# A four-layer graph network on one core: the uncovered edges' pass moved into the engines' programs, side work of the first node stage redistributed, and the second layer's marks compared against a row in PSUM

## Chip, cores and metric

The kernel runs on 1 core of one Trainium2 chip. The metric is device time in microseconds of one execution. Engines are named as in the profile: PE (matmul), PEld (its weight load), DVE (vector), ACT (scalar), POOL (gpsimd), SP (the queue that issues most DMAs).

## What is computed

Four residual graph layers over N = 6250 nodes of 64 features and E = 200000 edges, sorted by target `dst`:

```
h = relu(layernorm(x));  x = x + L(h)          for L = L0, L1, L2, L3
L0: k = sigmoid(relu([h[dst],h[src]] @ cw1 + cb1) @ cw2 + cb2);  sum_dst k * sin(ph[src]-ph[dst]) + freqs, then a small MLP
L1: gelu(gelu([h[src],h[dst],edge_attr] @ W_m1 + b) @ W_m2 + b), summed over dst, then a small MLP
L2: twice: sum_dst dinv[src]*edge_weight*dinv[dst] * (h @ W)[src], batch norm
L3: twice: sum_dst norm * (h[src] @ W1 + h[src]*h[dst] @ W2) + h @ W1
```

## The kernel before

**Tiling.** Nodes stand in NT = 49 tiles of 128; node stages work through them in NCH = 13 chunks of 512 columns. Edges stand in NG = 392 groups of J = 4 tiles of 128. Since edges are sorted by target, the targets of a group lie in a window of WIN = 64 nodes that starts at the group's `base`; the sum over targets is a matmul against a one-hot of 64 columns, added into `m.E` at the base.

**Stages.** Each stage is a block with one program per engine. `Stage.close` (L246 to L249) clears the stage's semaphores one after the other on POOL and then has all engines meet. In order: setup; `layer0_nodes`; `layer0_edges`; `layer0_out`; `layer1_nodes`; `layer1_edges`; `layer1_out`; twice (`layer2_in`, `weighted_sums`, `leftover_sums`, `layer2_out`); twice (`layer3_in`, `stored_sums`, `leftover_sums`, `layer3_out`).

**`layer1_edges`.** One loop over the 392 groups; each engine handles a group at a lag of its own. POOL issues four indirect DMAs a group (`gather_program`, L578: 128 source rows each) into one of four row buffers. PE waits for them in L1531 (transposes with `identity`), which ends the group's first product; DVE's next group starts with L1556 (one-hot of targets, from a row that SP loads), which waits for L1531 of two groups earlier. DVE then makes the one-hots L602, L1565 and L1567, which read the row of ids `ids` in PSUM, and in the first 41 of 49 turns of eight groups four marks (L1573): `mark = (iota16[0:width] == column of the edge)`, 343, 490 or 441 wide by stretch, float16 row in SBUF to bf16 in SBUF. PE multiplies them in L1494 into incidence pieces, which are stored for the third and fourth layers. 704 marks are 343 wide, 352 are 490 wide, 256 are 441 wide.

**Sums of the later layers.** `weighted_sums` (layer 2) and `stored_sums` (layer 3) load the stored incidence, multiply it with the node table on PE (L1843, L2316) and add the result window by window into `m.E` on DVE (L1883, L2382), DVE one batch behind PE. Groups that the stored incidence doesn't cover at all ("late groups") are gathered and multiplied beside it (L578, L1850, L2338). DVE reads the window starts into registers first (`window_bases`, L623: 12 or 16 tile starts at once, and 1 or 2 group starts).

**`leftover_sums`.** After each of the four sums a separate pass takes two groups per turn for edges that no window covered. Turn counts come from the data at run time (`inner` is 1 or NG / 2, `outer` 1 or more); for this input both are 1, so a pass is one turn: ACT copies ids (L2411), POOL gathers 8 tiles (L2419), PE multiplies (L2429), DVE adds (L2451); then, in a second stage, DVE moves all windows on (L2462, L2463). Both stages end in `Stage.close`.

**`layer0_nodes`.** PE's chunk loop makes hidden layers (L804), gate products `ab` (L809) and phases `ph` (L825); ACT stores and applies tanh and relu (L438, L776, L778); DVE waits for the window loads, makes targets relative (L480 to L484), and then per chunk adds biases (L735 from `ab`, L739 from `ph`), reduces the sine's argument (L463 to L467) and does one part of the columns of the weighted marks (`WeightedColumns.part`). After the loop DVE stores the columns in 16 bit (`keep`, L686, L687), splits gate terms in three bf16 parts (L753, L755), and splits the edge weights (`degree_weights`, L697 to L701). POOL zeroes 4 rows of `m.B` once all phases are there (L762), and `m.E` (L765). ACT takes the sine of each chunk (L784) and copies what PE transposes (L835) back (L793, L794); its first copy waits for `keep`. SP stores tables (L853, L857).

## Time and profile before

| | us |
|---|---|
| median of 3 runs (6716.19 to 6729.53) | 6719.29 |
| the profiled execution, as the runs are timed | 6720.69 |
| its span in the trace | 6718.9 |
| `layer1_edges`, first gather to the last window moved on | 2354 to 4399 |
| `layer0_nodes` | 57 to 183 |

Per engine over the span: PE 5202.3 us busy (77%), DVE 4366.8 (65%), POOL 4367.0 (65%), ACT 2158.6 (32%). A timeline row reads: start, length, engine, line, operation, output <- input, count, and in brackets the idle time ahead of it with what ended it.

### The profile page before, as it was taken

How to read it: one execution, taken by the hardware profiler on the slowest of the kernel's cores; microseconds unless marked ns; L12 is line 12 of the kernel's file. 1: busy time of each engine (PE TensorE's matmuls, PEld its weight loads, DVE VectorE, ACT ScalarE, POOL GpSimd, SP SyncE). 2: the span in 40 equal slices, each digit the busy share in tenths (PEclk: the TensorE clock that was granted, in tenths of full speed). 3: DMA queues.
4: the chain of work that ended last, by engine and by line, in shares of the span. 5: the costliest groups of instructions: out<-in, count | busy, mean ns of one | idle time of the engine just before them, and what ended most of it. 6: DMA issues, size and time to landing. Idle time of an engine off the chain costs nothing. (4 is left out here: it accounts for less than half of the span.)

```text
span 6718.9 us, 171421 instructions
## 1 busy us (share of the span) xinstructions
PE 5202.3 (77%) x50340; PEld 4007.4 (60%) x50340; DVE 4366.8 (65%) x14512; ACT 2158.6 (32%) x7206; POOL 4367.0 (65%) x4479
## 2 busy tenths in 40 slices
PE   5788899978788688888888888866764677388686
PEld 3677777755555355655556666546763677277475
DVE  7888888888899556666666665445434543555555
ACT  2333444444454133334445553232211221100100
POOL 0677777777777077777777777727752775077374
PEclk9999999677788599999999998878886888699798
DMA  2555555666666234344444554337882788288585
GB/s 69 150 152 154 160 168 173 184 196 199 208 226 222 66 104 107 107 107 119 119 128 142 157 159 112 76 105 264 308 325 98 270 302 319 85 317 284 179 302 158
DMA packets 491056, 1189.12 MB, mean 177 GB/s; under 512 B 224848, under 2 KB 259022, under 8 KB 461780
## 3 DMA queue, kind: packets, MB, share of 16 engines
q1 hardware_dynamic: 282778, 678.93, 29.3%
q0 software_dynamic: 167936, 262.17, 17.0%
q10 hardware_dynamic: 40032, 244.07, 9.3%
q8 instruction: 172, 2.82, 0.2%
q14 instruction: 138, 1.13, 0.0%
HBM read 916.33 MB, written 265.18 MB: 176 GB/s over the span
## 5 line engine op out<-in xcount | busy, mean ns | idle before, releaser
L578 POOL DMA_INDIRECT node_arrays<-tab,gather_ids x3920 | 3814.6, 973 | 1426.1 <-issue 1139.6
L1000 PE MATMUL bank<-node_arrays 128*128 128x147 bf16 (+5 forms) x3528 | 705.0, 376 | 257.6 <-ACT node_arrays L952 253.0
L1843 PE MATMUL bank<-node_arrays 128*64 128x72 f32 (+3 forms) x13720 | 683.8, 267 | 110.4 <-DMA node_arrays<-inc 110.4
L1531 PEld LDWEIGHTS bank<-identity,node_arrays 128*80 128x80 f32 x3136 | 391.1, 162 | 582.1 <-DMA node_arrays<-tab,gather_ids 503.0
L1843 PEld LDWEIGHTS bank<-node_arrays 128*64 128x64 f32 x13720 | 659.8, 160 | 117.0 <-DMA node_arrays<-inc 113.4
L1556 DVE TENSOR_SCALAR node_arrays<-node_arrays,window_node_ids 64x512 f32<-64x512 int32 x392 | 202.6, 517 | 777.2 <-PE bank L1531 422.7
L1013 PE MATMUL bank<-onehot,node_arrays 128*128 128x64 f32 x3136 | 663.0, 381 | 45.5 <-ACT onehot L966 40.8
L1531 PE MATMUL bank<-identity,node_arrays 128*80 128x128 f32 x3136 | 465.4, 296 | 267.9 <-DMA node_arrays<-tab,gather_ids 266.9
L1000 PEld LDWEIGHTS bank<-node_arrays 128*128 128x128 bf16 x3528 | 411.0, 132 | 435.3 <-ACT node_arrays L952 248.3
L1013 PEld LDWEIGHTS bank<-onehot,node_arrays 128*128 128x128 f32 x3136 | 596.5, 284 | 92.8 <-ACT onehot L966 59.0
L1036 DVE SCALAR_TENSOR_TENSOR node_arrays<-bank,near_tile_columns 128x384 bf16<-128x384 f32 x1176 | 648.4, 602 | 3.4
L578 POOL DMA_INDIRECT edge_weights<-tab,gather_ids x512 | 483.1, 943 | 257.2 <-issue 142.9
L1883 DVE TENSOR_TENSOR node_arrays<-node_arrays,bank 128x3 f32 (+4 forms) x2352 | 376.3, 160 | 347.8 <-PE bank L1843 120.8
L1453 ACT CAST node_arrays<-bank 128x343 bf16<-128x343 f32 (+2 forms) x896 | 452.8, 540 | 17.4 <-PE bank L1494 14.9
L1517 PE MATMUL bank<-w_w_m,node_arrays 96*128 96x64 f32 x3136 | 455.4, 291 | 3.7 <-ACT node_arrays L1475 0.7
L966 ACT ACTIVATE onehot<-node_arrays,gates 128x64 f32<-128x64 bf16 x1568 | 417.4, 343 | 120.6 <-ACT node_arrays L952 114.3
L1528 PE MATMUL bank<-node_arrays 96*80 96x512 f32 x784 | 424.5, 624 | 35.3 <-DMA node_arrays<-in_ea_T 35.1
L971 ACT ACTIVATE gates<-gate_inputs,w_cb 128x4 f32<-128x4 f32 x392 | 116.6, 297 | 1005.9 <-DVE gate_inputs L1076 992.1
L2316 PE MATMUL bank<-node_arrays 128*128 128x224 bf16 (+2 forms) x3332 | 350.8, 267 | 108.6 <-DVE node_arrays L2382 67.5
L1517 PEld LDWEIGHTS bank<-w_w_m,node_arrays 96*128 96x128 f32 x3136 | 400.5, 200 | 35.6 <-ACT node_arrays L1475 9.6
L2382 DVE TENSOR_TENSOR node_arrays<-node_arrays,bank 128x7 f32 (+2 forms) x1792 | 293.1, 164 | 165.9 <-issue 51.8
L2316 PEld LDWEIGHTS bank<-node_arrays 128*128 128x128 bf16 x3332 | 300.1, 102 | 153.4 <-DVE node_arrays L2382 54.1
(274 smaller groups left out, 8109.1 us busy)
## 6 DMA issues: line engine op xcount, KB each, us to landing
node_arrays<-inc SPq DMA_DIRECT2D x52, 2352.0 KB
node_arrays<-inc SPq DMA_DIRECT2D x60, 1764.0 KB
node_arrays<-in_dst_rows SPq DMA_DIRECT2D x784, 128.0 KB
node_arrays<-tab,gather_ids POOLq DMA_INDIRECT x3936
inc<-node_arrays ACTq DMA_DIRECT2D x36, 1176.0 KB
node_arrays<-inc SPq DMA_DIRECT2D x28, 1400.0 KB
node_arrays<-inc SPq DMA_DIRECT2D x28, 1344.0 KB
node_arrays<-inc SPq DMA_DIRECT2D x12, 2940.0 KB
```

What stands on the lines that cost most here:

```text
L578: nc.gpsimd.indirect_dma_start(rows[:, u * J + j, :], None, table, bass.IndirectOffsetOnAxis(ap=m.idx[:, u, j:j + 1], axis=0)).then_inc(ga ...
L966: last = nc.scalar.activation(m.onehot[:, g.b, j, :], oh1[:, g.b, j, :], ACT.Copy, scale=m.kgate[:, g.b, j:j + 1])
L1000: last = nc.tensor.matmul(build_banks[j][:, 0:g.stretch.width], scaled[g.b][:, j, k, :], mark[:, g.b, j, 0:g.stretch.width], start=(k == 0 ...
L1013: last = nc.tensor.matmul(m.ps[2 + g.b][:, 0:WIN], rows[:, g.u * J + j, 0:2 * D], m.onehot[:, g.b, j, :], start=(j == 0), stop=(j == J - 1))
L1036: nc.vector.scalar_tensor_tensor(out=scaled[g.b][:, j], in0=bc(ids.unsqueeze(1), [P, 3, P]), scalar=lo[:, j:j + 1], in1=bc(near_w[:, g.hal ...
L1453: kept.inc(nc.scalar.copy(unit(g, g.half, g.u * s.per_group + j), build_banks[j % 2][:, 0:s.width].rearrange("p (t c) -> p t c", c=s.win)))
L1517: last = nc.tensor.matmul(m.ps[2 + g.b][:, j * D:(j + 1) * D], m1[:, g.b, j * P:(j + 1) * P], w["w_m2"][:], start=True, stop=True)
L1528: nc.tensor.matmul(z, left[:, g.b, :], right[:, g.b, :], start=True, stop=False)
L1531: last = nc.tensor.matmul(z[:, j * P:(j + 1) * P], rows[:, g.u * J + j, :], m.ident[:], start=False, stop=(j == J - 1))
L1843: last = nc.tensor.matmul(out, buf.table[:, t, :], inc[:, :, t, :], start=(t < 2), stop=(t >= NT - 2))
L1883: add = nc.vector.tensor_tensor(m.E[:, at], m.E[:, at], m.ps[2 + old.h][:, k * win:(k + 1) * win], ALU.add)
L2316: last = nc.tensor.matmul(out, buf.table[:, t, 0:2 * D], inc[part][:, :, k, :], start=(t == 0), stop=(t == NT - 1), skip_group_check=True)
```

## The change

1. The pass over uncovered edges moves into the programs of `weighted_sums` and `stored_sums`. A class `Leftovers` gives POOL, PE and DVE a nested loop of their own with run-time counts, one group per turn (`inner` is 1 or NG). POOL's loop stands at the end of its program; PE's after the matmuls of the last batch; DVE's ahead of the additions of the last batch. DVE now copies the ids (formerly ACT), moves on only the group at hand, and the two stages of `leftover_sums` are gone. Each of the four sums gets six more semaphores, and the kept ones are seven instead of six.
2. `layer0_nodes`: the windows' work moves from ahead of DVE's chunk loop into chunks 2 and 3, later column parts one or more chunks on; the subtractions of the weights' split go into chunks 9 and 11 on DVE, its copies, and `keep`, to ACT; POOL's zeroing of 4 rows is cut into one memset per chunk; of `m.E` POOL zeroes the second half and ACT the first.
3. `layer1_edges`: PSUM bank 6 holds the whole id row (490 float32) and the marks are compared with it instead of with the float16 row in SBUF.

```diff
+        self.left_rows, self.left_onehot = (self.marks[:, split + 2 * k * J * WIN:split + 2 * (k + 1) * J * WIN].bitcast(
+            F32).rearrange("p (j w) -> p j w", j=J) for k in range(2))
+        self.idx = sb("gather_ids", [P, SLOTS + 1, J], I32)
-        self.idx = sb("gather_ids", [P, SLOTS, J], I32)
...
-            step(nc.vector.tensor_scalar(inner, beyond, float(NG // 2 - 1), 1.0, ALU.mult, ALU.add))
+            step(nc.vector.tensor_scalar(inner, beyond, float(NG - 1), 1.0, ALU.mult, ALU.add))
...
     def part(self, nc, v, step, c, landed, base_in):
+            v.wait_ge(landed, 48)
+            v.wait_ge(base_in, 16)
+            step(nc.vector.tensor_copy(m.dstrel[:], m.dstrel[:].bitcast(I32)))
+            step(nc.vector.tensor_tensor(self.combo, rel[:, dense], self.base, ALU.subtract))
+        if c == 3:
+            step(nc.vector.tensor_tensor(m.dstrel[:], m.dstrel[:], bc(m.bases.unsqueeze(2), [P, NG, J]), ALU.subtract))
+            step(nc.vector.tensor_scalar(m.nodeid[:], m.bases[0:WIN, :], m.iotap[0:WIN, :], None, ALU.add))
...
-    def keep(self, nc, step):
-        step(nc.vector.tensor_copy(self.kept_lo, self.lo))
-        return nc.vector.tensor_copy(self.kept_combo, self.combo)
-assert len(STEPS) == 6 and NCH >= 8
-def degree_weights(nc, m, step):
-    rest = m.F[:, NW // 4:NW // 4 + NG * J]
-    step(nc.vector.memset(m.dw[:, :, 3:4], 1.0))
-    step(nc.vector.tensor_copy(rest, m.ew[:]))
-    for k in range(3):
-        step(nc.vector.tensor_copy(m.dw[:, :, k], rest))
-        step(nc.vector.tensor_tensor(rest, rest, m.dw[:, :, k], ALU.subtract))
+    def keep(self, nc):
+        nc.scalar.copy(self.kept_lo, self.lo)
+        return nc.scalar.copy(self.kept_combo, self.combo)
...
@@ layer0_nodes @@
             step = Chain(v, dve)
             step(nc.vector.tensor_scalar(w["b_ph"][0:D, :], w["b_ph"][0:D, :], PI / 2, None, ALU.add))
-            v.wait_ge(base_in, 16)
-            finish_windows(nc, m, v, step, landed, lambda: columns.relative(nc, step))
+            nc.vector.memset(m.dw[:, :, 3:4], 1.0).then_inc(dw_set, 1)
             sine_step = Chain(v, sine)
             for c in range(NCH):
                 lo, n = chunk(c)
...
                 v.wait_ge(phd, c + 1)
                 reduced_sine(nc, sine_step, Q[:, lo:lo + n], turns[:, 0:n]).then_inc(args, 1)
                 v.wait_ge(args, c + 1)
-                if rest := columns.part(nc, step, c):
+                if rest := columns.part(nc, v, step, c, landed, base_in):
                     rest.then_inc(rest_set, 1)
-            v.wait_ge(ln.stored, NCH)
+                if c in (9, 11):
+                    k = (c - 9) // 2
+                    v.wait_ge(dw_set, 2 + k)
+                    nc.vector.tensor_tensor(columns.rest, columns.rest if k else m.ew[:], m.dw[:, :, k],
+                                            ALU.subtract).then_inc(dw_rest, 1)
             v.wait_ge(ab, NCH)
-            columns.keep(nc, step).then_inc(columns_kept, 1)
             for _, tiles in HALVES:
                 left = ab3[:, tiles, D:P]
                 for k in range(3):
...
                     if k < 2:
                         step(nc.vector.tensor_tensor(left, left, to, ALU.subtract))
                 v.sem_inc(parts_set, 1)
-            degree_weights(nc, m, step)
+            v.wait_ge(dw_set, 4)
         @block.gpsimd
         def _(pool):
-            pool.wait_ge(ph, NCH)
-            nc.gpsimd.memset(m.B[0:4, :], 0.0).then_inc(zeroed, 1)
+            for c in range(NCH):
+                lo, n = chunk(c)
+                pool.wait_ge(ph, c + 1)
+                nc.gpsimd.memset(m.B[0:4, lo:lo + n if c + 1 < NCH else NW], 0.0).then_inc(zeroed, 1)
             pool.wait_ge(gate_out, 32)
             pool.wait_ge(parts_set, 2)
-            nc.gpsimd.memset(m.E, 0.0).then_inc(zeroed, 1)
-            pool.wait_ge(zeroed, 2)
+            nc.gpsimd.memset(m.E[:, HALVES[0][1].stop * P:], 0.0).then_inc(zeroed, 1)
+            pool.wait_ge(zeroed, NCH + 1)
         @block.scalar
         def _(act):
...
                                      bias=w["b_pf"][0:D, :]).then_inc(upd, 1)
                 nc.scalar.activation(T1[D:P, lo:lo + n], m.ps[2 + c % 2][D:P, 0:n], ACT.Relu,
                                      bias=w["b_pf"][D:P, :]).then_inc(upd, 1)
+                if c in (2, 10):
+                    if c == 10:
+                        act.wait_ge(dw_rest, 1)
+                    nc.scalar.copy(m.dw[:, :, c // 10], m.ew[:] if c == 2 else columns.rest).then_inc(dw_set, 1)
+            act.wait_ge(rest_set, 1)
+            columns.keep(nc).then_inc(columns_kept, 1)
+            act.wait_ge(dw_rest, 2)
+            nc.scalar.copy(m.dw[:, :, 2], columns.rest).then_inc(dw_set, 1)
             for c in range(NCH + 1):
                 if c < NCH:
                     lo, n = chunk(c)
...
                     act.wait_ge(tn, c)
                     if c == 1:
                         act.wait_ge(columns_kept, 1)
+                        act.wait_ge(dw_set, 4)
                         act.wait_ge(rest_out, 16)
                     turned = m.ps[6 + (c - 1) % 2][:, 0:n].rearrange("p (t f) -> p t f", f=P)
                     nc.scalar.copy(qn3[:, t:t + k, 0:D], turned[:, :, D:P])
                     nc.scalar.activation(qn3[:, t:t + k, D:P], turned[:, :, 0:D], ACT.Identity,
                                          scale=-1.0).then_inc(tnd, 1)
+            act.wait_ge(gate_out, 32)
+            act.wait_ge(parts_set, 1)
+            n = HALVES[0][1].stop * P
+            nc.scalar.copy(m.E[:, 0:n], bc(m.iota[:, 0:1], [P, n])).then_inc(first_zeroed, 1)
+            act.wait_ge(first_zeroed, 1)
         @block.tensor
         def _(pe):
...
@@ layer1_edges @@
-    ids = m.ps[6][:, 0:P]
+    columns = m.ps[6][:, 0:WIDEST]
+    ids = columns[:, 0:P]
...
-            step(nc.vector.tensor_copy(ids, m.iota[:, 0:P]))
+            step(nc.vector.tensor_copy(columns, m.iota16[:]))
...
-                                last = nc.vector.tensor_scalar(mark[:, g.b, j, 0:width], m.iota16[:, 0:width],
+                                last = nc.vector.tensor_scalar(mark[:, g.b, j, 0:width], columns[:, 0:width],
                                                                m.near[:, 0, at_j:at_j + 1], None, ALU.is_equal)
...
+def all_landed(pool, gathered, groups, slots):
+    for u in range(slots):
+        pool.wait_ge(gathered[u], 16 * J * len(range(u, groups, slots)))
+class Leftovers:
+    def __init__(self, nc, m, st, table, inner, outer, weights=None):
+        self.nc, self.m, self.table, self.inner, self.outer, self.weights = nc, m, table, inner, outer, weights
+        self.gathered = m.gathered[SLOTS]
+        self.ids_set, self.plain, self.marked, self.rows_in, self.seg, self.moved = (st.sem("left_" + n) for n in (
+            "ids_set", "plain_onehot", "onehot", "rows_in", "segments", "moved"))
+    def pool(self, pool):
+        nc, m = self.nc, self.m
+        with pool.Fori(0, self.outer):
+            with pool.Fori(0, self.inner):
+                pool.wait_ge(self.ids_set, 1)
+                pool.sem_clear(self.ids_set)
+                for j in range(J):
+                    nc.gpsimd.indirect_dma_start(
+                        m.left_rows[:, j, :], None, self.table,
+                        bass.IndirectOffsetOnAxis(ap=m.idx[:, SLOTS, j:j + 1], axis=0)).then_inc(self.gathered, 16)
+                pool.wait_ge(self.gathered, 16 * J)
+                nc.gpsimd.dma_reset(range(self.gathered.num, self.gathered.num + 1))
+                pool.sem_clear(self.gathered)
+                pool.sem_inc(self.rows_in, 1)
+    def tensor(self, pe):
+        nc, m = self.nc, self.m
+        with pe.Fori(0, self.outer):
+            with pe.Fori(0, self.inner):
+                pe.wait_ge(self.marked, 1)
+                pe.sem_clear(self.marked)
+                pe.wait_ge(self.rows_in, 1)
+                pe.sem_clear(self.rows_in)
+                for j in range(J):
+                    last = nc.tensor.matmul(m.ps[7][0:D, 0:WIN], m.left_rows[:, j, :], m.left_onehot[:, j, :],
+                                            start=(j == 0), stop=(j == J - 1))
+                last.then_inc(self.seg, 1)
+    def vector(self, v):
+        nc, m, rest = self.nc, self.m, self.m.dstrel[:]
+        wide = [P, J, WIN]
+        with v.Fori(0, self.outer):
+            with v.Fori(0, self.inner) as i:
+                mine = rest[:, ds(i, 1), :].rearrange("p a j -> p (a j)")
+                nc.vector.tensor_copy(m.idx[:, SLOTS, :], m.src[:, ds(i * J, J)]).then_inc(self.ids_set, 1)
+                nc.vector.tensor_tensor(m.left_onehot, bc(m.iota[:, 0:WIN].unsqueeze(1), wide), bc(mine.unsqueeze(2), wide),
+                                        ALU.is_equal).then_inc(self.plain if self.weights is not None else self.marked, 1)
+                if self.weights is not None:
+                    v.wait_ge(self.plain, 1)
+                    v.sem_clear(self.plain)
+                    nc.vector.tensor_tensor(m.left_onehot, m.left_onehot,
+                                            bc(self.weights[:, ds(i * J, J)].unsqueeze(2), wide),
+                                            ALU.mult).then_inc(self.marked, 1)
+                base, = window_bases(nc, v, m.base_i, i, 1)
+                v.wait_ge(self.seg, 1)
+                v.sem_clear(self.seg)
+                nc.vector.tensor_tensor(m.E[0:D, ds(base, WIN)], m.E[0:D, ds(base, WIN)],
+                                        m.ps[7][0:D, 0:WIN], ALU.add).then_inc(self.moved, 1)
+                nc.vector.tensor_scalar(mine, mine, float(-WIN), None, ALU.add).then_inc(self.moved, 1)
+                nc.vector.tensor_scalar(m.base_i[:, ds(i, 1)], m.base_i[:, ds(i, 1)], float(WIN), float(N),
+                                        ALU.add, ALU.min).then_inc(self.moved, 1)
+                v.wait_ge(self.moved, 3)
+                v.sem_clear(self.moved)
...
@@ weighted_slots, stored_slots @@
-def weighted_slots(eng, body):
+def weighted_slots(eng, body, ahead_of_last=None):
...
     for n in range(4 * PAIRS, 4 * PAIRS + TAIL + 1):
+        if n == 4 * PAIRS + TAIL and ahead_of_last:
+            ahead_of_last(eng)
         body(batch(n), batch(n - 1), batch(n - 2))
...
+    if ahead_of_last:
+        ahead_of_last(eng)
     body(None, batch(STORED_BATCHES // 2 - 1, 1), batch(STORED_BATCHES // 2 - 1, 0))
...
@@ weighted_sums (stored_sums alike) @@
             gather_program(nc, m, pool, buf.rows, dr["tab2"], idx_set, seg, gathered, turns, NG - WEIGHTED_LATE, SLOTS)
+            all_landed(pool, gathered, NG - WEIGHTED_LATE, SLOTS)
+            left.pool(pool)
...
-            weighted_slots(pe, share)
+            weighted_slots(pe, share, left.tensor)
...
-            weighted_slots(v, share)
+            weighted_slots(v, share, left.vector)
...
@@ stored_sums, vector @@
+            def leftovers(eng):
+                summed.done(eng, STORED_BATCHES - 2)
+                left.vector(eng)
+            stored_slots(v, share, leftovers)
...
@@ gnn_kernel (the third and fourth convolution alike) @@
-            weighted_sums(nc, m, dr, f"l2e{conv}")
-            leftover_sums(nc, m, dr, f"l2r{conv}", left_turns2, left_rounds2, WeightedBuffers(m).rows, m.ew)
+            weighted_sums(nc, m, dr, f"l2e{conv}", left_turns2, left_rounds2)
```

## Rows read from the trace of the kernel before

**Rows 1.** The page: POOL's busy tenths in 40 slices of 168 us.
```profile
POOL 0677777777777077777777777727752775077374
```

**Rows 2.** Lines view, POOL, 2350 to 4050 us (marks made): busy us, mean ns, idle ahead.
```profile
L578 POOL DMA_INDIRECT node_arrays<-tab,gather_ids x1299 | 1300.1, 1001 | 463.7 <-issue 343.8 <-ACT gather_ids L591 68.1 <-PE bank L1531 29.3
```

**Rows 3.** The same view, 4100 to 4390 us (no marks).
```profile
L578 POOL DMA_INDIRECT node_arrays<-tab,gather_ids x230 | 217.9, 947 | 70.1 <-issue 62.8 <-PE bank L1531 5.5 <-ACT gather_ids L597 1.8
```

**Rows 4.** Timeline of `layer1_edges`, 490-wide marks.
```profile
3102.87 1.10 DVE L1573 TENSOR_SCALAR node_arrays<-iota_free,near_columns 128x490 bf16<-128x490 f16 x4
3103.00 1.54 POOL L578 DMA_INDIRECT node_arrays<-tab,gather_ids  x1 [0.30 <-issue]
```

**Rows 5.** Timeline of `layer1_edges`, no marks; the DVE row reads the PSUM id row.
```profile
4201.43 0.94 POOL L578 DMA_INDIRECT node_arrays<-tab,gather_ids  x1 [0.30 <-issue]
...
4201.96 0.67 DVE L1567 TENSOR_TENSOR onehot_src<-bank,node_arrays 128x512 bf16<-128x512 f32 x1
```

**Rows 6.** Windows, 490- and 441-wide: us; PE, PEld, DVE, ACT, POOL busy; clock; DMA.
```profile
3000.00:3420.00 420.00, 364.45 (x2706) 243.70 (x2705) 268.82 (x810) 173.48 (x397) 323.37 (x317) 0.96 0.43 118
3690.00:4050.00 360.00, 317.31 (x2316) 222.20 (x2316) 229.03 (x703) 202.77 (x477) 275.94 (x276) 0.91 0.52 157
```

**Rows 7.** One line: DVE L739, a tensor_scalar that reads PSUM; least, median, most ns.
```profile
L739 DVE TENSOR_SCALAR node_arrays<-bank,w_b_ph x13: 345/743/751, 70.3 to 145.1; 128x512 f32<-128x512 f32 x12, 128x128 f32<-128x128 f32 x1
```

**Rows 8.** Timeline at the end of `weighted_sums`, first convolution, and the pass behind.
```profile
5058.19 0.63 PE L1850 MATMUL bank<-onehot,node_arrays 128*64 128x64 f32 x8
5058.51 2.34 DVE L1883 TENSOR_TENSOR node_arrays<-node_arrays,bank 128x8 f32 x12 [7.89 <-PE bank L1843]
5061.27 0.21 DVE L1892 TENSOR_TENSOR node_arrays<-node_arrays,bank 64x64 f32 x1 [0.42 <-DVE node_arrays L1883]
...
5064.41 0.94 POOL L2419 DMA_INDIRECT node_arrays<-tab,gather_ids  x1 [50.85 <-ACTq L2408]
...
5070.75 1.09 PE L2429 MATMUL bank<-onehot,node_arrays 128*64 128x64 f32 x8 [11.93 <-DMA node_arrays<-tab,gather_ids]
...
5081.48 8.71 PE L2068 MATMUL bank<-node_arrays,w_fold 128*128 128x512 f32 x15 [4.58 <-PEq L249]
```

**Rows 9.** Timeline at the end of `stored_sums`, second convolution.
```profile
6645.42 3.17 DVE L2382 TENSOR_TENSOR node_arrays<-node_arrays,bank 128x10 f32 x16
...
6650.61 0.22 DVE L2374 TENSOR_TENSOR node_arrays<-node_arrays,bank 64x64 f32 x1 [2.01 <-issue]
...
6651.76 3.17 DVE L2382 TENSOR_TENSOR node_arrays<-node_arrays,bank 128x10 f32 x16 [0.51 <-PE bank L2316]
...
6675.21 3.58 PE L2517 MATMUL bank<-node_arrays,w_fold 128*128 128x512 f32 x4 [4.72 <-PEq L249]
```

**Rows 10.** One line: the register loads of tile starts on DVE's queue, ns.
```profile
L623 DVEq TENSOR_LOAD <-tile_window_base x308: 842/856/1136, 4509.7 to 6648.6; - x154
```

**Rows 11.** Timeline of the second half of `layer0_nodes`.
```profile
132.60 2.34 PE L825 MATMUL bank<-node_arrays,w_w_pp 64*128 64x512 f32 x4
...
135.15 5.50 DVE L467 TENSOR_SCALAR node_arrays<-node_arrays 128x512 f32<-128x512 f32 x1
...
144.44 0.43 DVE L467 TENSOR_SCALAR node_arrays<-node_arrays 128x512 f32<-128x512 f32 x1
...
148.90 0.37 ACT L793 COPY node_arrays<-bank 128x256 f32<-128x256 f32 x1 [13.28 <-issue]
...
162.46 7.43 SPq L857 DMA_DIRECT2D tab<-node_arrays  x2
...
177.87 1.79 DVE L701 TENSOR_TENSOR node_arrays<-node_arrays 128x1568 f32<-128x1568 f32 x1
182.66 0.29 DVE L904 COPY bank<-iota_free 128x128 f32<-128x128 f32 x1 [3.00 <-PEq L249]
```

**Rows 12.** Waits of SP's queue, 40 to 190 us.
```profile
SPq L860 <- DMA tab<-node_arrays: 8.7, 1, 8.7
```

**Rows 13.** Window over the chunk loop of `layer0_nodes`, columns as in rows 6.
```profile
60.00:135.00 75.00, 74.94 (x190) 40.87 (x188) 61.73 (x102) 25.27 (x40) 0.00 (x0) 1.00 0.15 44
```

105 lines of the change are left out of this document (24 added, 81 removed).

## The prediction

> **What bounds the kernel now.** I read the page first: POOL is at seven tenths in nearly every slice of the two gathering layers [rows 1], and a gather is one of POOL's instructions. Then the group of gathers by itself, once where marks are made and once where they are not. Where they are not, a gather takes 947 ns on average and the next begins 0.30 us later, so four take 5.0 us, and the idle time is almost all "issue": POOL waits for nobody [rows 3]. Where marks are made the mean is 1001 ns, with the same 0.30 us between [rows 2]. So `layer1_edges` runs at POOL's pace in both, and the group with marks costs 4 x 54 ns = 0.22 us more. The timeline shows how: a gather that meets the four marks takes 1.54 us instead of 0.94 [rows 4], while gathers that lie under one-hots made from the PSUM row keep their 0.94 [rows 5]. PE and DVE follow: in the 490-wide stretch PE is busy 364 of 420 us at a granted clock of 0.96, DVE 269 of 420 [rows 6]. The later layers I read at the end of each sum [rows 8, 9], the first node stage in its second half [rows 11, 12]; there everything is serial and the last step of a chain sets the time.
>
> **Part 3, the marks.** Taking away all that the marks do to the gathers is worth 1299 x 54 ns = 70 us over rows 2; the few marked gathers outside that window change nothing. This is the upper end. What is lost again: the marks get longer. Now four 490-wide ones take 1.10 us together [rows 4]. A tensor_scalar that reads PSUM took 345 ns for 128 columns and 743 ns for 512 [rows 7], 1.04 ns a column and 0.21 us fixed. Issued back to back, the fixed part is mostly hidden: I take 0.58 us for 490 (columns and a small rest), 0.53 for 441, 0.42 for 343; the upper bound is the whole length, 0.72, 0.67 and 0.57. Per group that adds 4 x 0.58 - 1.10 = 1.2 us at 490, about 1.0 at 441 and 0.7 at 343. DVE's idle time now is (420.0 - 268.8) / 79 groups = 1.9 us of a period of 5.3 in the 490-wide stretch, (360.0 - 229.0) / 69 = 1.9 of 5.2 in the 441-wide one [rows 6]; at a period of 5.0 there remain 1.6 and 1.7. So 1.2 fits, with 0.4 us to spare, in the narrowest place. DVE will be late there in some groups, when the target row from SP comes late; PE has (420 - 364) / 79 = 0.7 us of slack a group, and POOL works up to four groups ahead in four buffers, so single delays don't reach it. PE must get from 5.3 to 5.0 us a group with 4.6 us of work, also at the 0.91 clock of the 441-wide stretch (317 us in 69 groups = 4.6). I take 6 us off for groups in which one of the two is late on average: **-64 us**, bounds -73 and, with the marks at whole length, about -25 (rival 1).
>
> The Trainium skill speaks to both sides of this. Its page "SBUF — State Buffer", section "Who interferes with whom", says that a DVE tensor_scalar in a two-port mode holds a port pair that GpSimd needs, the other blocks until it is done, and that operands outside SBUF can't enter such a mode. No row here has a PSUM tensor_scalar beside a gather, so the rule supports what rows 5 only suggest for another operation; by it the gain is the full 70 us. Its page "VectorE: DVE Perf Modes", section on the TRN2 errata, prices a PSUM source at 120 cycles plus one a column at 0.96 GHz: an estimate of 635 ns for 490, 2.54 us for four, +1.4 us a group. That is against the change and would use 1.4 of the 1.6 us; by it the sum would be the same but for about 5 us.
>
> **Part 1, the pass over uncovered edges.** Now: in `weighted_sums` the last addition ends at 5061.48 and PE's first product of the next stage starts at 5081.48, 20.0 us; in `stored_sums` 6654.93 to 6675.21, 20.3 us [rows 8, 9]. Afterwards one stage end remains. The one before the pass takes 5061.48 to about 5064.4, 2.9 us with 19 semaphores cleared; seven more make it some 3.3 (by proportion at most 1 us more). So 16.7 and 17.0 us go. What comes back is what the new loop puts ahead of the last batch's additions. From the first of four gathers to PE's product it took 5070.75 - 5064.41 = 6.3 us [rows 8]. *Stored:* DVE is done with the batch before at 6648.6; id copy and hand-over 0.8, gathers 6.3, reset and hand-over on POOL 0.3, product 1.1, add, two small operations, their wait and two loop ends 1.3: 6658.4. Only then come the register loads (2.0 us idle ahead of L2374 [rows 9]; 0.86 of it for 16 tile starts [rows 10]), two adds with their waits 0.8 and the batch's 3.2: 6664.4 instead of 6654.9, so +9.5 less about 0.3 for loads that no longer meet a busy queue. Net 17.0 - 9.2 = 7.8 us a sum. *Weighted:* DVE idles 7.89 us until PE ends the last batch at 5058.8, from 5050.6 [rows 8]; POOL has been idle for 50 us. The four gathers fit in that time: landed and handed over at 5050.6 + 0.8 + 6.3 + 0.3 = 5058.0. PE goes on at 5059.0, product until 5060.1, DVE until 5061.4, register load 0.9, 12 adds 2.3, late group 0.6: 5065.4 instead of 5061.5. Net 16.7 - 3.9 = 12.8. Together 2 x 7.8 + 2 x 12.8 = **-41 us**. If the loops' branches and the queue reset cost 2 us more each time: -33; if the load and hand-over times are half of mine: -48.
>
> **Part 2, first node stage.** Now DVE ends at 179.66 and the next stage starts at 182.66 [rows 11]. Behind DVE stands another end: SP waited 8.7 us for the table's store after issuing it until 169.9, that is until 178.6 [rows 11, 12]. So removing the 15 us from L697 to L701 alone gives 1 us; the rest must come from an earlier store. The store's first half is issued at 162.46, once DVE's split of gate terms is done; the second needs ACT's last copies, too. What moves these: L467 takes 5.50 us at 135.15, beside POOL's one long memset, and 0.43 in other chunks; with a memset a chunk that is gone, -5.1. `keep` leaves DVE, about -1.5 (148.9, when ACT's waiting copy starts, is its end). Against it: ACT in chunk 10 waits for DVE's subtraction of chunk 9. PE is 6 us a chunk and done with chunk 12 at 134.9, so chunk 9 reaches DVE at about 126; sine argument and a subtraction like L701's 1.79 later it is 132. Then ACT copies 1568 columns (I take 1.5 us, L701 being 1.79), which holds up the last two chunks on PE from 134.9 to about 137; and chunk 11 has 1.8 us more on DVE. Split done at about 158 instead of 162. On ACT: subtraction in chunk 11 at 142.4, then a copy and the sine's table load (which lies in idle time today), 3 us for both and 1 for the first sines; the chain of copies that starts at 148.9 today starts at about 147 and ends at 161. Store issued until 166, landed 8.7 later at 174.7. 179.7 to 174.8 with three more semaphores: **-5 us**, between 0 (ACT's wait longer) and -8. DVE starting 7 us earlier gives nothing by itself: PE is busy for 74.94 of the first 75 us of its chunk loop [rows 13]. ACT's half of `m.E` (3072 columns, twice the 1568 above, 3 us) ends at 164 and lies under the store's landing; without that cover it would cost those 3 us.
>
> **Sum.** -64 - 41 - 5 = -110 on a span of 6718.9: 6608.9. Outside the span lie 6720.69 - 6718.9 = 1.8 us; the profiled execution is 1.4 us above the median of the runs. Forecast for the median: 6718.9 - 110 + 1.8 - 1.4 = 6609 us.
>
> **Rivals.**
> 1. *DVE becomes the bound in the wide stretches.* Marks cost their whole length: 4 x 0.72 - 1.10 = +1.8 us against 1.6 us of idle, plus waits of some 0.4 us that don't shrink: period 5.6 at 490 (+26 us on 88 groups), nothing gained at 441, the 343-wide groups still gain 34 us and those at other places a few. Part 3 gives some -25: 6648 us. For it: the idle time is mostly waits ahead of L1556; against it: L1567, 512 wide and with its ids from PSUM, takes 0.67 us and starts 0.53 us after the gather beside it [rows 5], that is, close behind the one-hots before it.
> 2. *The slower side: marks from PSUM hold POOL up as the ones from SBUF do.* Then POOL is exposed to 2.3 instead of 1.1 us a group. In proportion the excess of 70 us doubles: +70 instead of -64, and 6609 + 134 = 6743 us. It decides from an excess of 70 + 46 = 116 us on. Against it: rows 5.
> 3. *The new loop costs what it saves.* Each of its 4 passes 10 us more than counted, through branches, instruction fetches or the wait for all late gathers: 6609 + 40 = 6649 us. For it: gathers in `stored_sums` lie on the path; against it: today's pass has two loop levels too, and its first gather starts 2.9 us after the last addition, stage end included [rows 8].
>
> **Numbers.** Forecast 0.73, rival 1 0.12, rival 2 0.05, rival 3 0.06, others (such as PE's clock falling once it is busier) 0.04. The forecast's own range, by the bounds of its parts: -73 - 48 - 8 = -129 gives 6590, -50 - 33 + 0 = -83 gives 6636 (-50 being part 3 with the spare 0.4 us at 490 and 441 used up). To leave out no more than 2 in 10 the range goes up to rivals 1 and 3: 6590 to 6655. A measurement of this kernel tells about 0.2%, 13 us, from no change. Faster 0.92, within 0.03, slower 0.05.
>
> **What the profile after would show.** L578 in `layer1_edges` at about 950 ns throughout, marks at 0.5 to 0.75 us each with float32 input, DVE idle ahead of L1556 of 0.5 us or less at 490; period 5.0 us. Wrong if gathers stay near 1000 ns (rival 2) or L578 waits for PE or ACT (rival 1). From the last batch's end on PE to the next stage 9 to 13 us instead of 23. In the first stage no 5.5 us L467, ACT idle around 124 to 132, next stage at 178.

## The result, and the profile after

The kernel after takes 6675.35 us (median of 7 runs, 6664.72 to 6699.78) against 6719.29 before (now seven runs, 6710.96 to 6729.53): ratio 0.994, 95% interval 0.9924 to 0.9957. It is 44 us faster, where 110 were forecast; 6675 lies above the range. The profiled execution took 6664.72 us, span 6662.9, and was the fastest of the seven, so the spans of the two profiled executions differ by 56 us; the stages below make up 53.5 of them.

Lengths of the stages, from one meeting of all engines to the next, in us (in the two sums with the pass behind them):

| stage | before | after | difference | forecast |
|---|---|---|---|---|
| `layer0_nodes` | 128.2 | 125.9 | -2.3 | -5 |
| `layer1_edges` | 2050.4 | 2042.0 | **-8.4** | **-64** |
| weighted sums, 1st and 2nd | 584.7, 587.2 | 567.1, 576.4 | -17.6, -10.8 | -12.8 each |
| stored sums, 1st and 2nd | 365.9, 365.6 | 358.8, 358.3 | -7.1, -7.3 | -7.8 each |

Of the forecast's three terms one is there (part 1, -41), one came at half its size (part 2, -5) and one is missing (part 3, -64). First, what came as forecast in `layer1_edges`. The lines view of POOL, kernel after, 2340 to 4050 us, answers to [rows 2]:

```profile
L580 POOL DMA_INDIRECT node_arrays<-tab,gather_ids x1314 | 1248.3, 950 | 519.2 <-issue 346.0 <-PE bank L1547 82.8 <-ACT gather_ids L593 67.5
```

A gather beside marks now takes 950 ns, as one without marks does [rows 3]; 51 of the 54 ns are gone. But POOL now waits 82.8 us for PE (29.3 in [rows 2]): the prediction had named L578 waiting for PE as a sign of being wrong. In the timeline of the 490-wide stretch after, the answer to [rows 4], four marks are 2.61 us long and no gather under them is longer than 0.94:

```profile
3099.98 2.61 DVE L1589 TENSOR_SCALAR node_arrays<-bank,near_columns 128x490 bf16<-128x490 f32 x4
3100.47 0.94 POOL L580 DMA_INDIRECT node_arrays<-tab,gather_ids  x1 [0.30 <-issue]
```

Of the 1314 gathers in that window 804 overlap a mark, and the longest of these took 0.96 us; before, 450 overlapped one and took up to 1.96 us. So marks read from PSUM lengthened no gather. By the Trainium skill ("SBUF — State Buffer", "Who interferes with whom") a DVE instruction with at most one input in SBUF and outside the two-port modes doesn't contend with GpSimd. The 950 ns agree. (That an operand outside SBUF can't enter such a mode, which the prediction puts down to the same section, is stated on the Trainium skill's page "VectorE: DVE Perf Modes", "Why PSUM operands drop a tier".) The price for such an instruction in the Trainium skill ("VectorE: DVE Perf Modes", on the TRN2 errata), an estimate of 635 ns for 490 columns, stands against 2.61 / 4 = 0.65 us back to back, and was nearer than my 0.58.

Where the gain went shows when the stage is cut by the width of the marks. Us per group, from one addition of L1566 to the next, over groups with marks of one width (a group builds 2 windows of two tiles each, or 4 of one):

| groups | marks | before | after | over all of them |
|---|---|---|---|---|
| 0 to 127 | 343, 2 windows | 5.188 | 5.008 | -23 |
| 128 to 207 | 490, 2 windows | 5.299 | 5.026 | -22 |
| 208 to 255 | 343, 4 windows | 5.205 | 5.019 | -9 |
| 256 to 319 | 441, 4 windows | 5.220 | **5.943** | **+46** |
| 320 to 327 | 490, 4 windows | 5.456 | 5.783 | +3 |
| 328 to 391 | none | 4.927 | 4.850 | -5 |

The first 256 groups gained 54 us and ran at POOL's pace; the next 64 lost 46. The windows view after (490-wide; 441-wide; columns as in rows 6, which are its counterparts):

```profile
2985.00:3405.00 420.00, 376.28 (x2846) 247.39 (x2845) 398.92 (x858) 187.69 (x418) 318.13 (x335) 1.00 0.45 124
...
3700.00:4000.00 300.00, 255.80 (x1683) 178.40 (x1682) 231.52 (x512) 150.73 (x347) 194.56 (x205) 0.85 0.46 137
```

At 490 DVE is busy 95% and the clock is full; at 441, where marks are shorter, DVE is busy 77% and the granted clock is 0.85. So DVE's throughput isn't the limit there: the engines wait for each other. The waits view of 3700 to 4000 us in that stretch (us in total, times, longest):

```profile
PE bank L1510 <- DVE node_arrays L1589: 43.1, 34, 3.2
POOL node_arrays L580 <- PE bank L1547: 42.9, 15, 4.9
...
DVE node_arrays L1572 <- DMA node_arrays<-in_dst_rows: 32.6, 16, 3.4
DVE node_arrays L1572 <- PE bank L1547: 30.8, 12, 2.8
```

And one turn of it in the timeline, which repeats every 23.8 us, that is, once in four groups:

```profile
3692.44 0.35 ACTq L1473 DMA_DIRECT2D inc<-node_arrays  x1
...
3696.15 0.70 SPq L1443 DMA_DIRECT2D node_arrays<-in_dst_rows  x1
...
3701.45 0.48 DVE L1572 TENSOR_SCALAR node_arrays<-node_arrays,window_node_ids 64x512 f32<-64x512 int32 x1 [2.97 <-DMA node_arrays<-in_dst_rows]
...
3703.11 2.41 DVE L1589 TENSOR_SCALAR node_arrays<-bank,near_columns 128x441 bf16<-128x441 f32 x4
...
3705.66 0.55 PE L1510 MATMUL bank<-node_arrays,onehot_src 128*128 128x441 bf16 x2 [3.20 <-DVE node_arrays L1589]
...
3710.57 1.91 PE L1547 MATMUL bank<-identity,node_arrays 128*80 128x128 f32 x8
...
3712.64 0.48 DVE L1572 TENSOR_SCALAR node_arrays<-node_arrays,window_node_ids 64x512 f32<-64x512 int32 x1 [2.02 <-PE bank L1547]
```

Here ScalarE issues the store of a unit of tables (1.8 MB). The target rows requested behind it, at 3696.15, are there 5 us later, so DVE starts its slot (one engine's work on one group) 3 us late and has 2.41 us of marks at its end. PE, which takes marks first in its slot, idles 3.20 us. Then its clock is granted at half (1.2 GHz instead of 2.4) for 6.8 us, and the product that took 1.04 us takes 1.91. DVE, and soon POOL, wait for PE. Windows over the idle time and over what follows it:

```profile
3702.00:3706.00 4.00, 0.80 (x7) 0.42 (x5) 3.96 (x10) 0.59 (x1) 2.99 (x4) 1.00 0.35 69
3706.00:3713.00 7.00, 6.99 (x36) 4.59 (x34) 4.93 (x12) 3.04 (x7) 5.26 (x6) 0.60 0.21 46
```

This was the theory; the experiments had to show which links carry it. It must also explain why the 490-wide stretch, with the longest marks of all, lost nothing. A unit's store has a size of its own in each stretch: 0.69 MB in groups 0 to 127, 0.98 in the 490-wide groups 128 to 207, 1.37 in groups 208 to 255, 1.76 in the 441-wide ones. The longest waits of DVE for target rows go along with them: 1.7, 1.0, 1.9 and 3.4 us. The one of the 490-wide stretch (3060 to 3400 us):

```profile
DVE node_arrays L1572 <- DMA node_arrays<-in_dst_rows: 6.1, 10, 1.0
```

### The profile page after: what moved, and what is told of

It reads as the page before. It is cut to its first block and busy times, and to the rows that moved or that the text cites. A ratio compares the mean times of both kernels' runs of the same rounds, so it can differ in the third digit from the quotient of the medians.

```text
span 6662.9 us, 171099 instructions
## 1 busy us (share of the span) xinstructions
PE 5190.5 (78%) x50308; PEld 3985.9 (60%) x50308; DVE 4727.4 (71%) x14499; ACT 2183.1 (33%) x7208; POOL 4284.1 (64%) x4475
## 3 DMA queue, kind: packets, MB, share of 16 engines
q0 software_dynamic: 167424, 261.64, 17.2%
## 5 line engine op out<-in xcount | busy, mean ns | idle before, releaser
L580 POOL DMA_INDIRECT node_arrays<-tab,gather_ids x3920 | 3748.5, 956 | 1485.6 <-issue 1135.8
L1589 DVE TENSOR_SCALAR node_arrays<-bank,near_columns 128x343 bf16<-128x343 f32 (+2 forms) x1312 | 737.8, 621 | 0.0
L1015 PEld LDWEIGHTS bank<-node_arrays 128*128 128x128 bf16 x3528 | 410.2, 132 | 427.2 <-ACT node_arrays L967 241.7
L1510 PE MATMUL bank<-node_arrays,onehot_src 128*128 128x343 bf16 (+2 forms) x1312 | 349.1, 349 | 91.4 <-DVE node_arrays L1589 89.6
```

Source lines behind the costliest of these rows:

```text
L580: nc.gpsimd.indirect_dma_start(rows[:, u * J + j, :], None, table, bass.IndirectOffsetOnAxis(ap=m.idx[:, u, j:j + 1], axis=0)).then_inc(ga ...
L1015: last = nc.tensor.matmul(build_banks[j][:, 0:g.stretch.width], scaled[g.b][:, j, k, :], mark[:, g.b, j, 0:g.stretch.width], start=(k == 0 ...
L1589: last = nc.vector.tensor_scalar(mark[:, g.b, j, 0:width], columns[:, 0:width], m.near[:, 0, at_j:at_j + 1], None, ALU.is_equal)
```

## The experiments

Ratios are to the kernel before in the same session, with 95% intervals. "The 441-wide stretch" is groups 256 to 319.

**Part 3 alone.** The kernel before with

```
-    ids = m.ps[6][:, 0:P]
+    columns = m.ps[6][:, 0:WIDEST]
+    ids = columns[:, 0:P]
...
-                last = nc.vector.tensor_scalar(mark[:, g.b, j, 0:width], m.iota16[:, 0:width],
+                last = nc.vector.tensor_scalar(mark[:, g.b, j, 0:width], columns[:, 0:width],
```

> The kernel before with part 3 alone (marks read a row in PSUM). The trace after has layer1_edges at 2042.0 us against 2050.4: the 343- and 490-wide groups 0.18 to 0.27 us faster, the 441-wide groups 0.72 us slower. If part 3 owes nothing to parts 1 and 2, the same happens here: the stage at 2042 us, within 4, the 441-wide stretch at 5.9 us a group, all other stages as before, and the time 8 us under the kernel before, 0.9975 to 1.0005 of it. If the slow 441-wide stretch came from something that parts 1 or 2 brought (a semaphore, a buffer), it runs at 5.0 here and the time is 55 us under before.

Ratio 0.9986 (0.9963 to 1.0009), 441-wide stretch 5.938 us a group: the loss belongs to part 3 alone. `layer1_edges` took 2059 us, not 2042: the 343-wide groups with 4 windows ran at 5.39, with the clock at 0.87 in them. PE's waits for marks reach 2.5 us there, so that stretch, with its stores of 1.37 MB, can fall into the same pattern; in the profile after it didn't. Each stretch is measured in one profiled execution of a run.

**Parts 1 and 2 alone.** The kernel after with `m.iota16` in place of `columns` in that line.

> The kernel after with its marks reading the row in SBUF again: parts 1 and 2 alone. By the barriers of the two traces parts 1 and 2 give 42.8 + 2.3 us and small differences of other stages; expected ratio to before 0.9915 to 0.994, layer1_edges back at 2050 us, gathers under marks again at 1000 ns mean, 441-wide groups at 5.2 us.

Ratio 0.9931 (0.9909 to 0.9953), the stage 2052 us, the 441-wide stretch 5.29, as expected. As far as the intervals tell, the whole gain of 44 us came from parts 1 and 2.

**PSUM marks except in the 441-wide stretch and the eight groups behind.**

```
+    (m.iota16 if g.stretch.per == 1 and g.stretch.win > 7 else columns)[:, 0:width]
```

> The kernel after, with the marks of the 441-wide stretch and of the 490-wide groups of its end (72 of 328 groups) reading the row in SBUF again. Theory: the loss sits wholly in the long marks there. Then the first 256 groups stay at 5.01 us, the 441-wide stretch goes back to 5.2, layer1_edges takes 2042 - 46 - 3 = 1993 us, and the kernel is about 50 us faster than after (0.986 of before). Rival: the gain of the early stretches is taken back by whatever comes behind (the stores of built tables, arriving faster): then the 441-wide stretch stays above 5.5 and the stage above 2015 us.

Ratio 0.9848 (0.9807 to 0.9889), 6634.39 us. The first three stretches stay at 5.01, the 441-wide one goes to 5.33 (5.2 expected), the stage takes 2001 us (1993 expected). The loss sits in the long marks, and the rival (loss given on to whoever comes behind) falls. Windows and waits of 3700 to 4000 us:

```profile
3700.00:4000.00 300.00, 270.15 (x1965) 188.11 (x1963) 189.73 (x588) 171.78 (x402) 228.84 (x229) 0.92 0.53 159
```
```profile
DVE node_arrays L1572 <- DMA node_arrays<-in_dst_rows: 68.1, 27, 5.2
PE bank L1510 <- DVE node_arrays L1589: 24.9, 14, 2.3
```

Target rows are as late as in the kernel after, and later. PE's clock still falls, 11 times in the 16 turns of this stretch (15 times in the kernel after), and yet a group takes only 5.33 us, where the 343-wide groups take 5.19 to 5.21 with such marks in the kernel before. A late row and a fallen clock together don't make the loss while DVE has time in hand.

**The stretch's stores taken away from it.** Does the store matter, or the length of the marks by itself? The 16 stores are issued in the groups without marks, where each writes whatever its buffer then holds; the third and fourth layers so compute with other tables. ScalarE's waits for a free buffer are changed to match. There is a single execution of this kernel.

```
+    if s.win != 9:
         act.dma_start(dr["inc3"][...], inc[g.half][:, 0:NT * s.cols]).then_inc(stored[g.half], 16)
...
+    if old and not old.stretch and old.u == U - 1:
+        act.dma_start(...)
```

> The kernel after, with the 16 stores of 1.8 MB that the 441-wide stretch issues once in 4 groups issued in the stretch without marks behind it instead (each then writes whatever the buffer holds, so the later layer computes with other tables). Theory (burst and clock): each store holds up the target rows and gathers by some 3 us, DVE with its long marks can't make it up, PE waits over 3 us, its granted clock falls to half for 6.8 us and one group in four takes 7.5 us. Without the stores the 441-wide stretch runs at 5.0 to 5.1 us a group with the clock at full, 55 us less. Rival A (DVE's throughput: long marks alone are too much): it stays at 5.7 to 5.9. Rival B (the order of four windows a group on PE and ScalarE has no slack for long marks, whatever the DMAs do): also 5.7 or more, with PE's waits for marks of 3 us still there. The stretch behind it may get slower by up to 0.3 us a group through the moved stores.

The 441-wide stretch ran at 4.894 us a group with the same long marks; windows and waits of 3700 to 4000 and 3690 to 3990 us:

```profile
3700.00:4000.00 300.00, 273.62 (x2108) 187.00 (x2108) 287.44 (x635) 188.76 (x434) 226.85 (x241) 1.00 0.35 78
```
```profile
PE bank L1515 <- DVE node_arrays L1594: 13.3, 40, 0.8
```

The clock is 1.00, PE's waits for marks end at 0.8 us, DVE is busy 96% of the time: it can do it when nothing comes late. Rivals A and B fall. The stretch behind paid 0.40 us a group, with the moved stores in it (0.3 at most expected). Groups 208 to 255, whose stores weren't moved, ran at 5.29, the second run in which they did so.

**The same with marks from SBUF.** The edit above in the kernel after with `m.iota16`, a single execution again.

> The kernel after with all marks from SBUF and the 16 stores of the 441-wide stretch issued behind it (the same work left out of place as in the run with PSUM marks). Tells whether the stores cost anything when DVE has slack. By the theory that only DVE's missing slack lets them reach PE: the stretch runs at 5.17 to 5.2 us a group, gathers at 1000 ns mean, hardly faster than with the stores (5.22 to 5.29), against the 1.05 us that moving them gave with PSUM marks. If stores cost the same with either kind of marks, it falls below 5.0.

5.258 us a group, against 5.29 with the stores. With short marks the stores cost next to nothing, with long ones 1.05 us a group: neither alone does it, it takes both.

**Each store in quarters.** One of 0.45 MB per group, over the four groups behind:

```
+    def store_piece(act, unit_at, half, s, k):
+        n = s.cols * NT // U
+        act.dma_start(dr["inc3"][:, ds((unit_at - 2 * s.turn0) * (s.cols * NT) + s.at0 + k * n, n)],
+                      inc[half][:, k * n:(k + 1) * n]).then_inc(stored[half], 16)
```

> The kernel after with each store of a unit (1.8 MB in the 441-wide stretch, once in 4 groups) cut into four of 0.45 MB, one issued per group over the four groups behind; marks everywhere from PSUM. The run with the stores moved out of the 441-wide stretch has settled that the stores are needed for the slow period (4.89 us a group there instead of 5.94). Open: whether it is their burst or their bytes. Burst theory: a quarter store delays target rows and gathers by under 1 us, DVE's delay never reaches PE as a 3 us wait, the clock stays up: 441-wide stretch at 5.0 to 5.15, layer1_edges at 1990 us, 50 us faster than after (0.986 of before). Bytes theory: the same 1.8 MB per 4 groups beside the gathers keep the queues late all the time: 5.4 us or more there.

6619.92 us, ratio 0.9841 (0.9806 to 0.9876). The bytes are the same, the stretch runs at 5.045 and the clock at 0.98:

```profile
3700.00:4000.00 300.00, 269.57 (x2007) 180.42 (x2006) 274.05 (x605) 180.60 (x414) 227.31 (x239) 0.98 0.57 165
```

It moved 165 GB/s where the kernel after moved 137: the burst is it, not the bytes. `layer1_edges` took 1983.3 us, 67 less than before.

**In halves,** the second two groups behind the first.

> The kernel after with each store of a unit in two parts, the second issued two groups behind the first. Burst theory: a dose between whole stores (5.94 us a group in the 441-wide stretch) and quarters (5.05). If a delay is harmless until DVE's slack of some 0.4 us a group over PE's queue is used up, half the burst (0.9 MB, some 1.5 us of delay) gives 5.1 to 5.5 us with some 3 us waits of PE left; if the effect is in proportion to the burst, 5.3 to 5.5.

5.028 us a group, clock 1.00, one profiled run. Better than either guess: the effect isn't in proportion, and in this stretch it sets in between 0.9 and 1.8 MB.

**Quarters in the kernel before,** marks from SBUF.

> The kernel before (marks from SBUF, no part of the change) with its stores in quarters. The run with SBUF marks and moved stores kept 5.26 us a group in the 441-wide stretch, so with these marks the stores don't set the pace, POOL's 1000 ns gathers do. Expected: 441-wide stretch 5.2, layer1_edges 2045 to 2050 us, ratio 0.998 to 1.001. If the quarters were worth something without part 3 (a rival: late target rows also cost the kernel before), the ratio is 0.994 or less.

Ratio 1.0013 (0.9992 to 1.0034), the stretch 5.276, the stage 2056 us (2045 to 2050 expected): worth nothing without part 3.

**Which late transfer is the link?** Four buffers for target rows, each loaded two groups earlier; stores whole, all else as in after:

```
-                        ot_set.done(sp, g.g, 2)
-                        sp.dma_start(trow[:, g.b, :], ...).then_inc(trow_in[g.b], 16)
+                        ot_set.done(sp, g.g, 4)
+                        sp.dma_start(trow[:, g.u, :], ...).then_inc(trow_in[g.u], 16)
+                    if g := at(2):
                         pre.done(sp, g.g, 2)
```

> The kernel after, stores whole as in it, with four buffers instead of two for the target rows, each loaded two groups earlier; gathers, target windows and edge features are loaded when they were. Asks which late transfer is the link between a store and the fallen clock. In the trace after, DVE waits up to 3.4 us for target rows ahead of the slots in which PE then waits 3.2 us for marks. If target rows are the link, the 441-wide stretch goes to 5.0 to 5.2 us a group, DVE's waits for target rows are gone and the kernel is 45 us faster than after (0.987 of before). If late gathers or edge features do the same through PE, the stretch stays at 5.6 or more.

6621.98 us, ratio 0.9859 (0.9817 to 0.9901), 441-wide stretch 5.11. Windows, and waits of 3690 to 3990 us:

```profile
3700.00:4000.00 300.00, 269.97 (x2011) 186.99 (x2012) 272.25 (x608) 178.80 (x414) 227.77 (x238) 0.96 0.55 166
```
```profile
DVE node_arrays L1573 <- PE bank L1548: 20.4, 10, 3.2
PEld bank L1548 <- DMA node_arrays<-tab,gather_ids: 19.6, 7, 3.6
...
PE bank L1511 <- DVE node_arrays L1590: 13.2, 45, 0.6
```

No wait of DVE for target rows is left, PE's waits for marks end at 0.6 us instead of 3.2, and the clock is 0.96, although whole stores still make gathers late by up to 3.6 us. Target rows were the link. The run tells one thing more: PE still waited for gathers up to 2.8 us here and its clock fell five times in the stretch, with long marks, and all that cost some 4 us against quarters (5.11 to 5.045 over 64 groups).

**Marks later in PE's order.** A semaphore of their own for the marks, and

```
                         oh.done(pe, g.g)
-                        if g.stretch:
-                            build(g, 0)
...
                         msgp.inc(last)
                     if old and old.stretch:
-                        build(old, 1)
+                        marked.done(pe, old.g)
+                        build(old, 0)
...
                         pre.inc(last)
+                    if old and old.stretch:
+                        build(old, 1)
```

with ScalarE's copies moved to match.

> The kernel after with marks counted by a semaphore of their own and PE's two table products of a group moved behind its tally, one-hot and message products (and ScalarE's copies behind its second gelu and first gelu to match). PE then has some 2.5 us of work between the one-hots and the first use of a mark. If PE's wait for marks is the link that turns a late DMA into a fallen clock, the 3 us waits shrink to under 1 us, the 441-wide stretch goes to 5.0 to 5.3 us a group and the kernel is 40 us or more faster than after. If instead the clock falls because of waits for DMA data (gathers, target rows) that no order of PE's own work removes, the stretch stays at 5.6 or more.

A miss: 6774.69 us, ratio 1.008 (1.0053 to 1.0107), slower than before; 490-wide 5.29, 343-wide with 4 windows 5.67, 441-wide 6.36. Waits of 3690 to 3990 us:

```profile
PE bank L1521 <- DVE node_arrays L1568: 60.6, 35, 5.0
...
DVE node_arrays L1573 <- DMA node_arrays<-in_dst_rows: 40.3, 12, 4.5
```

No wait of PE for marks (L1510) is left in this view: the edit took it away, and put another in its place. PE's slot now starts with the tally (L1521), which may be overwritten only when DVE has done its addition of the group before (L1568), and DVE does that addition behind its marks. So PE waits up to 5.0 us for DVE at the head of its slot, where it waited 3.2, and its clock falls 16 times in the 16 turns of the stretch. The expectation had asked only whether the wait for marks shrinks; the run shows that the order on PE can't hide a late DVE as long as one tally buffer ties the two together.

**Both edits.**

> Both edits together: stores in quarters and marks later in PE's order. By either theory at least as good as the better of the two: 441-wide stretch at 4.95 to 5.05, layer1_edges at 1988 us, ratio to before 0.985. If the new order costs something by itself (PE now waits for ScalarE's copies before its next group), the 343- and 490-wide stretches show it: above 5.02 us a group.

6609.68 us, ratio 0.9824 (0.9792 to 0.9857), the stretch 5.046, stage 1988 us; 343- and 490-wide 5.03 and 5.02, so the order costs next to nothing when nothing is late. From quarters alone it can't be told apart.

**The first node stage.** With quarters, and in `layer0_nodes`:

```
-                if c in (2, 10):
-                    if c == 10:
+                if c in (2, 12):
+                    if c == 12:
...
-                if c in (9, 11):
-                    k = (c - 9) // 2
+                if c in (9, 12):
+                    k = (c - 9) // 3
```

> The kernel with stores in quarters, and in layer0_nodes ScalarE's second copy of the degree weights and DVE's second subtraction moved from chunks 10 and 11 behind chunk 12. In the trace after, ScalarE waits 8.0 us in chunk 10 for DVE's subtraction and then copies for 3.69 us while PE waits for its chunk; the first sine of the last pass starts at 150.6. Theory: this late start is what holds the stage's end at 180.8 (the last store of the table is issued only at 166.3 and lands 11.3 us later). With the move the sines start near 146 and the stage ends at 176.5, within 1.5. Rival: the end is set by something else (DVE's split of the gate terms, SP's queue): then it stays at 180, within 1. The rest as in the run with quarters, ratio 0.984.

The stage took 123.4 us, against 125.9 both in the kernel after and in the run with quarters alone: 2.5 us less, where 4.3 (180.8 to 176.5) were expected. (Its end at 177.4 can't be compared with 180.8 as it stands, as the stage began 0.9 us earlier.) The sines start 95.2 us into the stage instead of 95.7, not 4.6 earlier: ScalarE now waits 5.6 us for DVE's second subtraction. So the late sines didn't hold the end, and the theory fails. The rival had named DVE's split and SP's queue, but took it that the end would then stay. What moved is DVE's split of the gate terms, whose last instruction ended 103.5 us into the stage here and 106.1 in the kernel after:

```profile
156.54 1.02 DVE L752 CAST node_arrays<-node_arrays 128x1600 bf16<-128x1600 f32 x1
```

The table's stores are issued behind it, and the stage's end moved by the same 2.5 us. The time (6618.8 us, ratio 0.9844, 0.9807 to 0.9881) doesn't tell 2 or 3 us from none.

## Why the prediction was wrong, step by step

**Part 3, first step: right.** "Taking away all that the marks do to the gathers" was to be worth 54 ns a gather; it was 51 (1001 to 950), and in 256 of 328 groups the period fell to 5.01 to 5.03 as forecast.

**Part 3, lengths: a little small.** I took 0.58, 0.53 and 0.42 us; back to back they took 0.65 (2.61 / 4), 0.60 (2.41 / 4) and 0.50 (2.01 / 4). At 490 the group got 1.5 us longer, not 1.2, and it fitted all the same: DVE was busy 95%. Rival 1 put the loss in the wrong place and in the wrong resource; 490 gained its full 0.27 us a group. Its sum was wrong, too: +26 at 490, -34 at 343 and a few elsewhere make some -10 and not -25, that is, about 6663 us and not 6648. The range was drawn up to 6655 by it; by its own pieces it would have ended nearer to the 6675 measured, still short of it. And the bound of -73 goes beyond the 70 that the same paragraph calls the upper end; nothing else hangs on that.

**Part 3, the step that failed.** "DVE will be late there in some groups, when the target row from SP comes late; PE has (420 - 364) / 79 = 0.7 us of slack a group, and POOL works up to four groups ahead in four buffers, so single delays don't reach it", and for that 6 us. The cause was seen and its size mistaken by 50 us. I compared means: in the 441-wide stretch DVE's idle time of 1.7 us a group against 1.0 of longer marks (1.35 measured). But that idle time was the reserve for a delay that comes once in four groups. It stood in the kernel before already, and there hardly reached PE (waits of 3700 to 4000 us):

```profile
DVE node_arrays L1556 <- DMA node_arrays<-in_dst_rows: 51.6, 29, 4.3
PE bank L1494 <- DVE node_arrays L1573: 12.4, 10, 2.0
```

An estimate from these rows: a reserve of 1.9 us a group makes up 7.6 us between two stores, more than the longest delay of 4.3. Afterwards DVE's slot takes 4.54 us of 5.02, so 0.5 us a group is left, 2 us between two stores, less than the delay of 3. The delay then passes through the marks to PE, and grows there: PE's idle 3.2 us is followed by 6.8 us at half clock, in which its slot takes 7.6 us, more than POOL's buffers cover (POOL waits for PE up to 4.9 us). The runs show the links one by one: no stores, no loss (4.89); stores in parts, no loss (5.03 to 5.05); whole stores but target rows in time, hardly any (5.11); short marks, hardly any from the stores (5.29 against 5.26). With quarters the stage gained 67 us: the forecast's 64 was there to be had, with one more edit.

The clock's own share is bounded, not measured. It fell about as often with short marks (11 of 16 turns in the run with PSUM marks but at 441) at 5.33 us a group, and five times with target rows in time at 5.11. So a fallen clock is not enough by itself. (With short marks POOL's pace is 5.2 us, which leaves PE 0.2 us a group more as well.) Whether a late DVE would be, with PE at full clock throughout, no run shows.

**Part 1: right in total.** -42.8 against -41. The pieces, after, at the end of the first weighted sum and of the last stored sum, which answer to [rows 8, 9]:

```profile
5035.20 0.21 DVE L1985 TENSOR_TENSOR node_arrays<-node_arrays,bank 64x64 f32 x1 [0.41 <-DVE node_arrays L1976]
...
5036.77 1.05 POOL L1687 DMA_INDIRECT onehot_src<-tab,gather_ids  x1 [38.55 <-DVE gather_ids L1716]
...
5043.73 0.63 PE L1705 MATMUL bank<-onehot_src 128*64 128x64 f32 x8
...
5049.23 0.21 DVE L1985 TENSOR_TENSOR node_arrays<-node_arrays,bank 64x64 f32 x1 [0.42 <-DVE node_arrays L1976]
5052.08 2.90 PE L2161 MATMUL bank<-node_arrays,w_fold 128*128 128x512 f32 x3 [7.72 <-PEq L251]
```
```profile
6598.39 2.57 DVE L2480 TENSOR_TENSOR node_arrays<-node_arrays,bank 128x10 f32 x13 [0.26 <-DVE node_arrays L2480]
...
6608.67 1.11 PE L1705 MATMUL bank<-onehot_src 128*64 128x64 f32 x8 [5.72 <-POOLq L1692]
...
6612.79 0.21 DVE L2472 TENSOR_TENSOR node_arrays<-node_arrays,bank 64x64 f32 x1 [2.42 <-issue]
...
6619.27 3.50 PE L2548 MATMUL bank<-node_arrays,w_fold 128*128 128x512 f32 x4 [9.48 <-PEq L251]
```

From the end of DVE's last addition of the batch before to the next stage it is 5052.08 - 5035.41 = 16.7 us instead of 5081.5 - 5050.6 = 30.9, a gain of 14.2 where I had 12.8; in the stored sum 6619.27 - 6600.96 = 18.3 instead of 6675.2 - 6648.6 = 26.6, 8.3 for 7.8. The two weighted sums gave 17.6 and 10.8, though, not 12.8 each. A single pair of profiles doesn't carry that, as the second sum took 564 to 583 us in the 11 profiled executions with part 1. But the means of these 11 against the three without it are -17.2, -9.8, -8.1 and -6.8, together -42.0: the total stands, and in the weighted sums it is put together from a part above the forecast and one below, whose cause stays open. Rival 3 had nothing in it.

**Part 2: right sign, half the size.** The timeline after, answering to [rows 11]:

```profile
130.90 1.79 DVE L745 TENSOR_TENSOR node_arrays<-edge_weights,node_arrays 128x1568 f32<-128x1568 f32 x1
132.73 3.69 ACT L784 CAST node_arrays<-node_arrays 128x1568 bf16<-128x1568 f32 x1 [8.03 <-DVE node_arrays L745]
...
136.37 0.43 DVE L469 TENSOR_SCALAR node_arrays<-node_arrays 128x512 f32<-128x512 f32 x1
136.75 0.80 PE L819 MATMUL bank<-node_arrays,w_w_pf 64*128 64x128 f32 x2 [4.30 <-ACT node_arrays L440]
...
140.15 0.75 DVE L735 TENSOR_SCALAR node_arrays<-bank,w_b_ph 128x512 f32<-128x512 f32 x1 [2.64 <-PE bank L840]
...
145.60 3.68 ACT L788 CAST node_arrays<-node_arrays 128x1568 bf16<-128x1568 f32 x1 [4.56 <-DVE node_arrays L745]
...
150.59 1.15 ACT L793 ACTIVATE node_arrays<-node_arrays 128x512 f32<-128x512 f32 x2
...
160.00 1.03 DVE L752 CAST node_arrays<-node_arrays 128x1600 bf16<-128x1600 f32 x1
161.54 7.43 SPq L872 DMA_DIRECT2D tab<-node_arrays  x2
...
166.14 2.77 ACT L809 COPY node_arrays<-iota_free 128x3072 f32<-128x3072 f32 x1
180.89 0.29 DVE L919 COPY bank<-iota_free 128x128 f32<-128x128 f32 x1 [19.86 <-PEq L251]
```

The 5.50 us instruction is gone, and DVE is no longer the end. The mis-sized term is ScalarE's copy of 1568 columns: 3.69 us, twice, where I took 1.5 from DVE's 1.79 for the same size. The first one held up PE by 4.30 us before the last chunk's hidden layer, PE then held up DVE by 2.64, and DVE's split ended at 161.0 instead of the 158 I had. The table's store was issued behind it, until 169.0 and not 166, and landed 8.7 us after that, as forecast: 177.6 instead of 174.7. ScalarE's own last copies ended at 166.3 instead of 161, but that was not the limit: in the 10 profiled executions with this stage unchanged they ended 110.2 to 111.5 us into the stage, and the store's issue ended at 114.1 in each.

## What to carry to other kernels

Idle time in front of an engine is not free because its mean is large: ask which late arrival it absorbs, how often that comes, and who waits behind. The slack between two such arrivals has to cover the longest wait in the waits view (4.3 us for the target rows in the kernel before); the average wait doesn't tell. Where an edit spends such slack, cut the burst that causes the delay, or load the waiting operand earlier: either made a part that had given 8 us give 65 to 67. And compare stages stretch by stretch: a stage that hardly moved held a gain of 54 us and a loss of 46.
